# A tuned adaLN attention, liquid scan and expert kernel on one core: the zero-padded `CD` matrix and the high part of `nl` move from ACT to DVE

## The chip, the cores and the metric

The kernel runs on one core of a Trainium2 chip. The time is the device time of one execution in microseconds (us). A core has a matmul engine (PE), three engines for elementwise work (DVE, ACT and POOL), and queues for transfers (SP among them). Each runs its own list of instructions in order, and they wait for one another through semaphores.

## The reference

All is float32. `x` is 64 sequences of 64 positions with 256 features. Three stages follow each other:

```python
# stage a, "cond": attention over x, H=16 heads of 64, one shared key and value head,
#   additive bias per head, causal and padding masks, one null key and value
# stage b, "attn": gated linear scan over the positions
xn   = rmsnorm(a_out, norm_w)
x_in, z = split(xn @ in_proj_w)                      # 512 each
x_in = silu(x_in)
a_mod = sigmoid(x_in @ A_proj_w + A_proj_b)          # decay, per position and channel
B_in, C_in = x_in @ B_proj_w, x_in @ C_proj_w        # 16 states
h_t  = a_mod_t[:, :, None] * sigmoid(A_base) * h_(t-1) + b_t[:, None, :] * x_t[:, :, None]
y_t  = einsum('bdn,bn->bd', h_t, c_t)
x    = x + a_out + ((y + D * x_in) * silu(z)) @ out_proj_w
# stage c, "cond2" and "ffn": attention with normalized q and k and a position bias,
#   then for each token the one of 8 experts (256 x 256) with the largest gate logit
x    = x + ffn(cond2(x))
```

## The kernel before

The 4096 tokens are cut into 32 tiles of 128 (two sequences each). A tile goes through stream a (attention), stream b (scan) and stream c (second attention and experts). The streams are software pipelined: the table `ORDER` writes out, for each engine, the sequence of steps of one iteration, as `stream.step@lag`; in iteration i the step works on tile i - lag. So one iteration works on stream a's parts of tiles i and i-1, the scan of tile i-2 (its end at i-3), and stream c of tiles i-3 and i-4. The same text orders fill, loop and drain; a step whose tile does not exist is left out.

Every engine has one counting semaphore for each stream. `RESULTS` names the results that a step counts (one for each instruction that signals), and `Progress.at(name, t)` gives the count at which that result of tile t is there. `TURNS` is the list of each PSUM bank's users in order: `b.gt@2>act.CD3` says that the bank's next user may begin when ACT's result `CD3` of that tile is done, since then `b.gt` has been read. `Banks.free` turns this into a wait.

The scan is computed within a tile without a loop over positions. Four levels of blocks (8 positions, then halves of 16, 32 and 64) each have an exponent matrix. The steps that matter here, with the engine in brackets:

- `b.a` (PE), `b.ae` (ACT, L1023), `b.ag` (DVE, L1294): exp of the decay's projection, then clipped and 1 added. `yT`, `nl` and `ae` are names of one buffer.
- `b.nl` (ACT, L1028 and L1029): the logarithm, twice from the same input: into `nl_hi`, whose type fp32r is float32 rounded for one-pass matmuls, and into `nl` in full float32, in place.
- `b.nh` (DVE, L1309): `nl_lo = nl - nl_hi`. With both parts, `b.E0` to `b.E3` (PE, L784) sum the exponents in two one-pass matmuls each.
- `b.BC` (DVE, L1317): the projections B and C of the tile, read from bank 0 and scaled into `Bt` and `Ct`; a level's 16 columns stand in their own stripe of 32.
- `b.gt` (PE, L769 and L770): both transposed into bank 7: rows 32 l to 32 l + 31 belong to level l.
- `b.BT` (ACT, L1034 and L1037): the left half is copied to `BTt`. Of the right half four copies of 32 rows each go into `CD[rows of l, l, :]`; `CD` is 128 x (4 x 128), and zero elsewhere, from a `memset` in the setup (L1514).
- `b.G` (PE, L775): `BTt` times `CD`, all four levels at once; `b.Gm` (DVE, L1323) masks the result; `b.m0` to `b.m3` (PE, L795) mix with it.

Around them stand steps of the other streams. On DVE, ahead of `b.nh`: `c.S0`, `c.S1` (L1213, scores from PSUM into `c_prob`) and `a.xn` (L1152). On POOL: `c.addb` (L1534, adds the bias to `c_prob`, waits for `c.S1`), directly followed by `c.addm` (L1543, adds the mask; it waits for `c.addb` and a mask that is there early), then `b.dx` (L1567) and `b.u0` to `b.u3` (L1574). On PE: `c.ex3`, `a.xt` (L632; bank 0, whose user before is `b.bc`, free at `dve.Ct`), `b.gt`, `b.E0`, `a.O0`, `a.O1` (L707), `b.E1` (bank 7, whose user before is `b.gt`), `b.E2` (bank 2, whose user before is `a.O0`), `b.E3`, `b.G`. On ACT: `b.nl`, `a.PT0`, `a.PT1`, `b.BT`, `a.xnT`, `b.E0`, `a.O0`.

Of the kernel before, what the change touches and what calls it, by code (L numbers as in the profile page):

```python
# [28 lines left out]
P = 128  # L29
S = 64  # L30
BT = P // S
# [9 lines left out]
NLV = 4  # L41
LVW = 32
# [8 lines left out]
ALU = mybir.AluOpType  # L51
# [7 lines left out]
def constants():  # L59
# [36 lines left out]
    for name, a in parts.items():  # L96
# [20 lines left out]
        a.c@2 c.st2@4 b.xn@2 c.c@4 c.cl@4 b.yl@2 c.lg@4 b.x1@3 c.oh@4 b.xg@2 a.st@0 b.zg@2  # L117
        c.ac0@4 c.st@3 b.xi@2 c.mk@3 c.xn@3 a.S0@1 c.ac1@4 a.S1@1 c.kc@3 c.V@3 c.ks@3 b.zi@2
        c.ac2@4 c.ac3@4 b.xl@2 a.mx@1 a.sub@1 c.K@3 a.den@1 a.mk@0 c.ac4@4 c.qs@3 b.ag@2 c.S0@3
        c.S1@3 a.xn@0 b.nh@2 b.BC@2 c.ac5@4 c.ac6@4 c.mx@3 c.sub@3 b.Gm@2 c.den@3 c.ac7@4  # L120
        a.K@0 a.V@0 b.t0@2 b.t1@2 b.t2@2 b.t3@2 a.st2@1 c.out@4""",
    "pool": """
        b.y@3 b.resid@2 a.addm@1 c.qsq@3 a.norm@1 c.addb@3 c.addm@3 b.dx@2 b.u0@2 b.u1@2 b.u2@2
# [4 lines left out]

RESULTS = {
# [6 lines left out]
}  # L136

# [18 lines left out]
    6: """  # L156
        b.out@3>dve.x1 c.qs@3>dve.qs c.O0@3>act.O0 c.eb@4>dve.out""",
    7: """
        c.ct@4>dve.cl c.oT@4>act.oT b.xiT@2>dve.xl b.gt@2>act.CD3 b.E1@2>act.E1 b.m0@2>dve.t0""",
}  # L160
MLP_BANKS = (5, 6, 7)

# [102 lines left out]
def build(nc, x, out, ins, consts_dram, consts_at):  # L265
    NT = x.shape[0] * x.shape[1] // P
    ctx = ExitStack()
    with ctx:
# [102 lines left out]
        ae = nl  # L371
# [86 lines left out]
        mlp_act = Progress(sem("mlp_act"), [(name, 0) for name in MLP_ACT])  # L458
        mlp_pe = Progress(sem("mlp_pe"), [(name, 0) for name in MLP_PE])
        mlp_dma = sem("mlp_dma")  # L460
        cd_zeroed = sem("cd_zeroed")
        x_loaded, xres_loaded, out_stored = (Transfers(sem(name), name)
                                             for name in ("x_loaded", "xres_loaded", "out_stored"))
        A.bias_folded, C.bias_folded = sem("bias_folded_a"), sem("bias_folded_c")
# [147 lines left out]
        def _(pe):  # L612
# [109 lines left out]
            def scan():  # L722
# [48 lines left out]

                def G(t):
                    pe.wait_ge(*banks.free("b.G", t))
                    pe.wait_ge(*act.at("CD3", t))
                    pe.matmul(banks["b.G"][:, :], BTt[:, :], CD[:, :, :], start=True, stop=True)\  # L775
                      .then_inc(p.done("G"), 1)

# [113 lines left out]
        def _(act):  # L891
# [78 lines left out]
            def scan():  # L970
                p, a, dve, pool = B.pe, B.act, B.dve, B.pool

                def rms(t):
                    act.wait_ge(*A.dve.at("c", t))
                    act.wait_ge(*p.at("xt", t - 1))
                    act.activation(yn[:, :], A.c[:, :], ACT.Square, accum_out=ss[:, :])\
                       .then_inc(a.done("ss"), 1)
                    act.wait_ge(*a.at("ss", t))
                    act.activation(r_l[:, :], ss[:, :], ACT.Ln, scale=1.0 / D, bias=eps6[:, :])\
                       .then_inc(a.done("r_l"), 1)  # L980
                    act.wait_ge(*a.at("r_l", t))
                    act.wait_ge(*dve.at("xn", t - 1))
                    act.activation(r_ms[:, :], r_l[:, :], ACT.Exp, scale=-0.5).then_inc(a.done("r"), 1)

                def xnT(t):
                    act.wait_ge(*p.at("xt", t))
                    act.wait_ge(*p.at("z", t - 1))
                    act.copy(ynT[0][:, :, :], banks["b.xt"][:, 0:D]).then_inc(a.done("xnT"), 1)


                def exp_x(t):
                    act.wait_ge(*p.at("x", t))
                    act.wait_ge(*p.at("xiT", t - 1))
                    act.wait_ge(*pool.at("u3", t - 1))
                    act.activation(xe[:, :], banks["b.x"][:, :], ACT.Exp, scale=-1.0).then_inc(a.done("xe"), 1)

                def exp_z(t):
                    act.wait_ge(*p.at("z", t))
                    act.wait_ge(*pool.at("y", t - 1))
                    act.activation(ze[:, :], banks["b.z"][:, :], ACT.Exp, scale=-1.0).then_inc(a.done("ze"), 1)  # L1000

                def sig_x(t):
                    act.wait_ge(*dve.at("xg", t))
                    act.activation(xe[:, :], xe[:, :], ACT.Ln).then_inc(a.done("xl"), 1)
                    act.wait_ge(*a.at("xl", t))
                    act.activation(xs[:, :], xe[:, :], ACT.Exp, scale=-1.0).then_inc(a.done("xs"), 1)

                def sig_z(t):
                    act.wait_ge(*dve.at("zg", t))
                    act.activation(ze[:, :], ze[:, :], ACT.Ln).then_inc(a.done("zl"), 1)  # L1010
                    act.wait_ge(*a.at("zl", t))
                    act.activation(zs[:, :], ze[:, :], ACT.Exp, scale=-1.0).then_inc(a.done("zs"), 1)

                def xiT_(t):
                    act.wait_ge(*p.at("xiT", t))
                    act.wait_ge(*p.at("bc", t - 1))
                    act.copy(xiT[0][:, :, :], banks["b.xiT"][:, :]).then_inc(a.done("xiT"), 1)


                def exp_a(t):  # L1020
                    act.wait_ge(*p.at("a", t))
                    act.wait_ge(*p.at("out", t - 1))
                    act.activation(ae[:, :], banks["b.a"][:, :], ACT.Exp, scale=-1.0).then_inc(a.done("ae"), 1)  # L1023

                def log_a(t):
                    act.wait_ge(*dve.at("ag", t))
                    act.wait_ge(*p.at("E3", t - 1))
                    act.activation(nl_parts[0][:, :], ae[:, :], ACT.Ln).then_inc(a.done("nh"), 1)  # L1028
                    act.activation(nl[:, :], ae[:, :], ACT.Ln).then_inc(a.done("nl"), 1)  # L1029

                def BT_(t):
                    act.wait_ge(*p.at("gt", t))
                    act.wait_ge(*p.at("G", t - 1))
                    act.copy(BTt[:, :], banks["b.gt"][:, 0:P]).then_inc(a.done("BT"), 1)  # L1034
                    for l in range(NLV):
                        rows = slice(l * LVW, (l + 1) * LVW)
                        act.copy(CD[rows, l, :], banks["b.gt"][rows, P:2 * P]).then_inc(a.done(f"CD{l}"), 1)  # L1037

                def E0u_(t):
                    act.wait_ge(*p.at("E0", t))  # L1040
                    act.wait_ge(*pool.at("y0", t - 1))
                    act.activation(E0u[:, :], banks["b.E0"][:, :], ACT.Exp).then_inc(a.done("E0u"), 1)

                def E(l):
                    def run(t):
                        act.wait_ge(*p.at(f"E{l}", t))
                        act.wait_ge(*dve.at(f"t{l}", t - 1))
                        if l:
                            act.wait_ge(*pool.at(f"u{l}", t - 1))
                        act.activation(Ef[l][:, :], banks[f"b.E{l}"][:, :], ACT.Exp, scale=-1.0)\  # L1050
                           .then_inc(a.done(f"E{l}"), 1)
                    return run

                def yT_(t):
                    act.wait_ge(*p.at("yT", t))
                    act.wait_ge(*p.at("out", t - 1))
                    act.copy(yT[:, :, :], banks["b.yT"][:, :]).then_inc(a.done("yT"), 1)

                return {"rms": rms, "xnT": xnT, "xe": exp_x, "ze": exp_z, "xs": sig_x, "zs": sig_z, "xiT": xiT_,
                        "ae": exp_a, "nl": log_a, "BT": BT_, "E0u": E0u_, "yT": yT_}\  # L1060
                    | {f"E{l}": E(l) for l in range(NLV)}
# [26 lines left out]
            def setup_bc():  # L1088
# [17 lines left out]
                for layer in range(2):  # L1106
# [10 lines left out]
                    act.activation(mh[3], mh[3], ACT.Ln).then_inc(mlp_act.done(f"l{layer}"), 1)  # L1117
                    act.wait_ge(*mlp_act.at(f"l{layer}", 0))
                    act.activation(mh[3], mh[3], ACT.Exp, scale=-1.0).then_inc(mlp_act.done(f"s{layer}"), 1)
                act.wait_ge(cd_zeroed, 1)  # L1120

            iterations(act, "act", {"a": attention(A), "b": scan(), "c": attention(C) | experts()},
                       before={0: setup_a, 2: setup_bc})
# [3 lines left out]
        def _(dve):  # L1127
# [140 lines left out]
            def scan():  # L1268
# [37 lines left out]
                def nh(t):  # L1306
                    dve.wait_ge(*act.at("nl", t))
                    dve.wait_ge(*p.at("E3", t - 1))
                    dve.tensor_tensor(nl_parts[1][:, :], nl[:, :], nl_parts[0][:, :].bitcast(F32), ALU.subtract)\  # L1309
                       .then_inc(d.done("nl"), 1)  # L1310

                def BC(t):
                    dve.wait_ge(*p.at("bc", t))
                    dve.wait_ge(*p.at("gt", t - 1))
                    for n, (dst, table, mark) in enumerate(((Bt, lam_b, "Bt"), (Ct, lam_c, "Ct"))):
                        src = banks["b.bc"][:, n * NST:(n + 1) * NST].unsqueeze(1).broadcast_to([P, NLV, NST])
                        dve.tensor_tensor(dst[:, :, 0:NST], src, table[:, :, :], ALU.mult)\  # L1317
                           .then_inc(d.done(mark), 1)

                def Gm_(t):  # L1320
                    dve.wait_ge(*p.at("G", t))
# [13 lines left out]
                def x1_(t):  # L1335
# [4 lines left out]
                       .then_inc(d.done("x1"), 1)  # L1340

                return {"xn": xn, "xg": xg, "zg": zg, "xi": xi_, "zi": zi_, "ag": ag, "BC": BC,
                        "nh": nh, "yl": low("yl", "b.xt", ynT), "xl": low("xl", "b.xiT", xiT), 
                        "Gm": Gm_, "x1": x1_} | {f"t{l}": mix(l) for l in range(NLV)}

            def experts():
# [163 lines left out]
            def setup_bc():  # L1510
                setup_b()
                setup_c()
                setup_mlp()
                dve.memset(CD[:, :, :], 0.0).then_inc(cd_zeroed, 1)  # L1514
                setup_experts()

            iterations(dve, "dve", {"a": attention(A), "b": scan(), "c": attention(C) | experts()},
# [132 lines left out]
```

## Time and profile before

| | |
|---|---|
| three runs | 1921.49, 1924.13, 1929.18 us, median 1924.13 |
| the profiled execution | 1921.49 us, of which 1919.7 us are the span of the trace |
| PE busy | 1751.2 us (91%) |
| DVE busy | 1276.9 us (67%) |
| POOL busy | 893.5 us (47%) |
| ACT busy | 807.7 us (42%) |
| granted TensorE clock, mean | 0.966 of full speed |

The profile has a page with sums and views of the trace: timelines (start, duration, instruction, idle time ahead of it and who ended it), waits by engine, groups of instructions with their mean duration, and stretches with busy times and the granted clock (1.00 is 2.4 GHz, 0.50 is 1.2 GHz). "Idle before" in brackets names the instruction whose end released the engine. A duration of an instruction counts also the time in which it had been issued and could not proceed. `bank` is any of the eight PSUM banks; buffer numbers are left out, so `u` is any of the four.

### The profile page before, as it was taken

The page shows a single profiled execution, that of the slowest core. Times are in us where ns is not written, and L with a number is a line of the kernel's source. Part 1 is how long each engine was busy: PE and PEld are TensorE (multiplying, and loading weights), DVE is VectorE, ACT ScalarE, POOL GpSimd, SP SyncE. Part 2 cuts the span into 40 slices and gives each one's busy share as a digit, 9 for nine tenths or more (in the row PEclk, how much of TensorE's full clock was granted, in tenths as well). Part 3 has the DMA queues.
Part 4 walks back from the last instruction along what each step waited for, and adds up shares of the span by engine and source line. Part 5 has one row for each costly group of instructions (what it writes and reads, how often), then busy time and mean ns, then how long its engine had stood idle before and what let it go on. Part 6 is the DMA issues. An engine that isn't in the chain of part 4 may idle for free.

```text
span 1919.7 us, 37680 instructions
## 1 busy us (share of the span) xinstructions
PE 1751.2 (91%) x11407; PEld 1373.9 (72%) x11407; DVE 1276.9 (67%) x2684; ACT 807.7 (42%) x1943; POOL 893.5 (47%) x552
## 2 busy tenths in 40 slices
PE   2378999999999999999999999999999999999875
PEld 1256777777777777777777777778777777787644
DVE  3555766777777667777776667777766677776542
ACT  1134344444444444444444444444444444444321
POOL 1025445555544445555444555554445555544341
PEclk9678999999999999999999999999999999999986
DMA  7110000000000000000000000000000000000000
GB/s 210 53 25 6 2 10 10 9 9 5 4 9 9 9 9 9 9 6 3 9 9 9 9 9 9 6 2 9 9 9 9 9 9 7 1 9 7 6 4 5
DMA packets 40185, 26.52 MB, mean 14 GB/s; under 512 B 19786, under 2 KB 38226, under 8 KB 40148
## 3 DMA queue, kind: packets, MB, share of 16 engines
q1 hardware_dynamic: 40148, 26.05, 5.4%
q8 instruction: 20, 0.33, 0.1%
q14 instruction: 17, 0.14, 0.0%
HBM read 21.33 MB, written 4.71 MB: 14 GB/s over the span
## 4 chain that ended last, share of the span: by engine, by line
PE 86%; DVE 4%; issue 3%; ACT 3%; POOL 2%; SPq 2%; DMA 0%; POOLq 0%; DVEq 0%; ACTq 0%
PE bank L715 12%; PE bank L661 12%; PE bank L618 8%; PE bank L620 7%; PE bank L619 7%; PE bank L683 6%; PE bank L795 6%; PE bank L707 4%; PE bank L696 3%; PE bank L810 3%; PE bank L671 3%; PE bank L784 3%; PE bank L644 2%; PE bank L639 2%; SPq L448 2%
## 5 line engine op out<-in xcount | busy, mean ns | idle before, releaser
L1543 POOL TENSOR_TENSOR a_prob<-a_prob,a_mask 128x1024 f32<-128x1024 f32 x32 | 76.2, 2382 | 264.5 <-DVE a_prob L1209 264.5
L1582 POOL TENSOR_TENSOR y<-y,u 128x512 f32<-128x512 f32 x128 | 162.4, 1269 | 54.1 <-DVE u L1331 49.1
L1331 DVE TENSOR_TENSOR u<-bank,Ef 128x512 f32<-128x512 f32 x128 | 88.5, 691 | 135.8 <-PE bank L795 135.8
L1529 POOL TENSOR_TENSOR c_prob<-c_qT 128x1024 f32<-128x1024 f32 x32 | 82.3, 2573 | 160.4 <-ACT c_qT L926 160.4
L1562 POOL TENSOR_TENSOR resid<-xres,a_c 128x256 f32<-128x256 f32 x32 | 23.6, 738 | 267.8 <-DVE x L1339 215.5
L661 PE MATMUL bank<-a_xnT,a_wq 128*128 128x128 f32 x1024 | 129.2, 281 | 10.2 <-DVE gate_w_lo L1417 10.2
L795 PE MATMUL bank<-u,Gm 128*128 128x512 f32 x256 | 130.9, 613 | 7.8 <-DVE Gm L1323 4.5
L661 PEld LDWEIGHTS bank<-a_xnT,a_wq 128*128 128x128 f32 x1024 | 126.0, 198 | 13.3 <-issue 10.4
L1574 POOL TENSOR_TENSOR u<-xe,Ef 128x512 f32<-128x512 f32 x96 | 122.8, 1294 | 0.0
L715 PE MATMUL bank<-c_wo,c_prob 128*128 128x256 f32 x512 | 121.4, 391 | 0.0
L715 PE MATMUL bank<-a_wo,a_prob 128*128 128x256 f32 x512 | 119.1, 386 | 1.7 <-ACT Ef L1050 1.7
L661 PE MATMUL bank<-c_xnT,c_wq 128*128 128x128 f32 x1024 | 119.6, 275 | 0.0
L661 PEld LDWEIGHTS bank<-c_xnT,c_wq 128*128 128x128 f32 x1024 | 116.9, 192 | 0.0
L618 PE MATMUL bank<-w_e_hi,cT_hi 128*128 128x512 f32 x256 | 114.6, 448 | 0.7 <-ACT c_qT L926 0.7
L715 PEld LDWEIGHTS bank<-c_wo,c_prob 128*128 128x128 f32 x512 | 96.3, 193 | 23.7 <-issue 10.0
L1534 POOL TENSOR_TENSOR c_prob<-c_prob,c_bias 128x1024 f32<-128x1024 f32 x32 | 80.7, 2520 | 58.3 <-DVE c_prob L1213 58.3
L1549 POOL TENSOR_TENSOR a_prob<-a_prob,a_rden 128x1024 f32<-128x1024 f32 x32 | 61.4, 1918 | 98.0 <-DVE a_mask L1227 95.3
L949 ACT COPY c_qT<-bank 128x512 f32<-128x512 f32 x64 | 34.5, 589 | 172.4 <-PE bank L696 172.4
L715 PEld LDWEIGHTS bank<-a_wo,a_prob 128*128 128x128 f32 x512 | 94.6, 190 | 16.2 <-ACT Ef L1050 2.5
L620 PE MATMUL bank<-w_e_hi,cT_lo 128*128 128x512 f32 x256 | 102.2, 399 | 0.0
L619 PE MATMUL bank<-w_e_lo,cT_hi 128*128 128x512 f32 x256 | 101.8, 398 | 0.0
L1309 DVE TENSOR_TENSOR nl_lo<-yT,nl_hi 128x512 fp32r<-128x512 f32 x32 | 86.9, 2717 | 0.0
(289 smaller groups left out, 4658.1 us busy)
## 6 DMA issues: line engine op xcount, KB each, us to landing
a_xin<-in_x SPq DMA_DIRECT2D x32, 128.0 KB, 2.6
xres<-in_x SPq DMA_DIRECT2D x32, 128.0 KB, 2.5
out<-acc SPq DMA_DIRECT2D x32, 128.0 KB, 1.7
a_wq<-in_L_cond_Wq SPq DMA_DIRECT2D x1, 1024.0 KB, 5.0
a_wo<-in_L_cond_Wo SPq DMA_DIRECT2D x1, 1024.0 KB, 7.0
c_wq<-in_L_cond_Wq SPq DMA_DIRECT2D x1, 1024.0 KB
c_wo<-in_L_cond_Wout SPq DMA_DIRECT2D x1, 1024.0 KB
u<-in_L_ffn_expert_w SPq DMA_DIRECT2D x3, 256.0 KB, 3.9
```

The source lines that it names most:

```text
L618: pe.matmul(out, lhs[0][:, k, :], rhs[0], start=first, stop=False)
L619: pe.matmul(out, lhs[0][:, k, :], rhs[1], start=False, stop=False)
L620: return pe.matmul(out, lhs[1][:, k, :], rhs[0], start=False, stop=last)
L661: mm = pe.matmul(bank(f"q{half}")[:, m * P:(m + 1) * P], X.wq[:, k, hp * P:(hp + 1) * P], X.xnT[:, k, :], start=k == 0, stop=k == KD - 1)
L683: mm = pe.matmul(bank(f"S{half}")[b * S:(b + 1) * S, m * P:(m + 1) * P], X.qT[:, 4 * half + m, b * S:(b + 1) * S], X.K[:, b, :], start=Tru ...
L715: mm = pe.matmul(bank("W")[:, 0:D], X.OT[:, hp, :], X.wo[:, hp, :], start=hp == 0, stop=hp == HP - 1)
L795: pe.matmul(banks[f"b.m{l}"][:, :], Gm[:, l, :], u[l][:, :], start=True, stop=True).then_inc(p.done(f"m{l}"), 1)
L1309: dve.tensor_tensor(nl_parts[1][:, :], nl[:, :], nl_parts[0][:, :].bitcast(F32), ALU.subtract)\
L1331: dve.tensor_tensor(tm[l][:, :], banks[f"b.m{l}"][:, :], Ef[l][:, :], ALU.mult)\
L1529: pool.tensor_tensor(qsq[:, :, :], X.qT[:, :, :], X.qT[:, :, :], ALU.mult)\
L1574: pool.tensor_tensor(u[l][:, :], xi[:, :], (E0u if l == 0 else Ef[l])[:, :], ALU.mult)\
L1582: pool.tensor_tensor(y[:, :], y[:, :], tm[l][:, :], ALU.add).then_inc(g.done(f"y{l}"), 1)
```

## The change

Two pieces of ACT's work are done on DVE.

First, `b.nl` computes the logarithm once, into `nl`. `b.nh` on DVE makes `nl_hi` as a copy of `nl` with a change of type, waits for it, and subtracts as before.

Second, the four copies into `CD` and the `memset` go. A new DVE step `b.CD`, between `c.ac6` and `c.mx`, multiplies the right half of bank 7, broadcast over the levels, by the constant table `level_rows` (1 where row // 32 is the level, else 0), and so writes all of `CD`, zeros too, in one instruction. `b.G` waits for DVE instead of ACT, and bank 7 is given on by DVE's `CD`.

```diff
 ORDER["dve"]:
-        c.S1@3 a.xn@0 b.nh@2 b.BC@2 c.ac5@4 c.ac6@4 c.mx@3 c.sub@3 b.Gm@2 c.den@3 c.ac7@4
+        c.S1@3 a.xn@0 b.nh@2 b.BC@2 c.ac5@4 c.ac6@4 b.CD@2 c.mx@3 c.sub@3 b.Gm@2 c.den@3 c.ac7@4
 RESULTS["act"]:
-            "qr": "qr_l qr", "rstd2": "rstd2_l rstd2", "nl": "nh nl", "BT": "BT CD0 CD1 CD2 CD3"},
+            "qr": "qr_l qr", "rstd2": "rstd2_l rstd2"},
 RESULTS["dve"]:
-            "BC": "Bt Ct", "nh": "nl",
+            "BC": "Bt Ct", "nh": "nh nl",
 TURNS[7]:
-        c.ct@4>dve.cl c.oT@4>act.oT b.xiT@2>dve.xl b.gt@2>act.CD3 b.E1@2>act.E1 b.m0@2>dve.t0""",
+        c.ct@4>dve.cl c.oT@4>act.oT b.xiT@2>dve.xl b.gt@2>dve.CD b.E1@2>act.E1 b.m0@2>dve.t0""",
 PE, G(t):
-                    pe.wait_ge(*act.at("CD3", t))
+                    pe.wait_ge(*dve.at("CD", t))
 ACT, log_a(t):
                     act.wait_ge(*dve.at("ag", t))
-                    act.wait_ge(*p.at("E3", t - 1))
-                    act.activation(nl_parts[0][:, :], ae[:, :], ACT.Ln).then_inc(a.done("nh"), 1)
                     act.activation(nl[:, :], ae[:, :], ACT.Ln).then_inc(a.done("nl"), 1)
 ACT, BT_(t):
                     act.copy(BTt[:, :], banks["b.gt"][:, 0:P]).then_inc(a.done("BT"), 1)
-                    for l in range(NLV):
-                        rows = slice(l * LVW, (l + 1) * LVW)
-                        act.copy(CD[rows, l, :], banks["b.gt"][rows, P:2 * P]).then_inc(a.done(f"CD{l}"), 1)
 ACT, end of the setup:
-                act.wait_ge(cd_zeroed, 1)
 DVE, nh(t):
                     dve.wait_ge(*act.at("nl", t))
                     dve.wait_ge(*p.at("E3", t - 1))
+                    dve.tensor_copy(nl_parts[0][:, :], nl[:, :]).then_inc(d.done("nh"), 1)
+                    dve.wait_ge(*d.at("nh", t))
                     dve.tensor_tensor(nl_parts[1][:, :], nl[:, :], nl_parts[0][:, :].bitcast(F32), ALU.subtract)\
                        .then_inc(d.done("nl"), 1)
 DVE, new:
+                def CD_(t):
+                    dve.wait_ge(*act.at("BT", t))
+                    dve.wait_ge(*p.at("G", t - 1))
+                    dve.tensor_tensor(CD[:, :, :],
+                                      banks["b.gt"][:, P:2 * P].unsqueeze(1).broadcast_to([P, NLV, P]),
+                                      const("level_rows").unsqueeze(2).broadcast_to([P, NLV, P]), ALU.mult)\
+                       .then_inc(d.done("CD"), 1)
 DVE, setup:
-                dve.memset(CD[:, :, :], 0.0).then_inc(cd_zeroed, 1)
```

## Rows read from the trace of the kernel before

**Rows 1.** The page: busy us of the engines; a group's busy us, mean ns

```profile
PE 1751.2 (91%) x11407; PEld 1373.9 (72%) x11407; DVE 1276.9 (67%) x2684; ACT 807.7 (42%) x1943; POOL 893.5 (47%) x552
...
L1309 DVE TENSOR_TENSOR nl_lo<-yT,nl_hi 128x512 fp32r<-128x512 f32 x32 | 86.9, 2717 | 0.0
```

**Rows 2.** Waits of PE, 300 to 1700 us: total us, times, longest

```profile
PE bank L632 <- DVE Ct L1317: 26.2, 25, 1.1
PE bank L784 <- ACT a_prob L956: 4.4, 25, 0.2
```

**Rows 3.** Timeline of DVE, 892 to 899 us: start, us, instruction, idle before and releaser

```profile
892.67 0.40 DVE L1152 TENSOR_SCALAR a_xn<-a_xin,a_mv,a_rstd 128x256 f32<-128x256 f32 x1
892.99 2.89 DVE L1309 TENSOR_TENSOR nl_lo<-yT,nl_hi 128x512 fp32r<-128x512 f32 x1
...
895.94 0.21 DVE L1317 TENSOR_TENSOR Ct<-bank,lam_c 128x64 f32<-128x64 f32 x1
...
898.14 1.22 DVE L1220 TENSOR_REDUCE c_mx<-c_prob 128x16 f32<-128x1024 f32 x1 [1.08 <-POOL c_prob L1543]
```

**Rows 4.** Timeline of POOL, 892 to 899 us

```profile
892.83 2.50 POOL L1534 TENSOR_TENSOR c_prob<-c_prob,c_bias 128x1024 f32<-128x1024 f32 x1 [1.56 <-DVE c_prob L1213]
895.41 2.70 POOL L1543 TENSOR_TENSOR c_prob<-c_prob,c_mask 128x1024 f32<-128x1024 f32 x1
```

**Rows 5.** Timeline of PE, 894.5 to 901 us

```profile
896.21 0.44 PE L632 MATMUL bank<-consts,a_xn 128*128 128x128 f32 x2 [1.06 <-DVE Ct L1317]
```

**Rows 6.** Timeline of POOL, 1772 to 1778 us

```profile
1772.48 2.37 POOL L1543 TENSOR_TENSOR c_prob<-c_prob,c_mask 128x1024 f32<-128x1024 f32 x1 [0.46 <-PE bank L784]
```

**Rows 7.** Lines L1309 and L1029, whole span: ns minimum/median/maximum, first and last start

```profile
L1309 DVE TENSOR_TENSOR nl_lo<-yT,nl_hi x32: 684/2891/2901, 126.4 to 1822.0; 128x512 fp32r<-128x512 f32 x32
...
L1029 ACT ACTIVATE yT<-yT x32: 612/615/617, 125.1 to 1820.6; 128x512 f32<-128x512 f32 x32
```

**Rows 8.** Groups of DVE, 300 to 1700 us: busy us, mean ns; and line L1294

```profile
L1232 DVE TENSOR_TENSOR c_prob<-c_prob,c_mx 128x1024 f32<-128x1024 f32 x25 | 30.6, 1225 | 0.9
...
L1323 DVE TENSOR_TENSOR Gm<-bank,consts 128x512 f32<-128x512 f32 x26 | 18.0, 692 | 28.6 <-PE bank L775 28.6
...
L1278 DVE TENSOR_SCALAR xe<-xe 128x512 f32<-128x512 f32 x26 | 11.1, 427 | 6.9 <-ACT xe L995 6.9
...
L1294 DVE TENSOR_SCALAR yT<-yT x25: 1729/1732/1739, 342.0 to 1656.8; 128x512 f32<-128x512 f32 x25
```

**Rows 9.** Timeline of ACT, 896 to 901 us

```profile
896.97 0.27 ACT L1034 COPY BTt<-bank 128x128 f32<-128x128 f32 x1 [2.54 <-PE bank L770]
897.13 1.10 ACT L1037 COPY CD<-bank 32x128 f32<-32x128 f32 x4
```

**Rows 10.** Groups of DVE in the setup, 62 to 72 us: busy us, mean ns

```profile
L1410 DVE CAST w_a_hi<-c_prob 128x512 fp32r<-128x512 f32 x2 | 0.8, 420 | 0.0
```

**Rows 11.** Timeline of all engines, 1826 to 1833 us

```profile
1828.65 1.26 POOL L1574 TENSOR_TENSOR u<-xe,u 128x512 f32<-128x512 f32 x1
1828.76 1.18 DVE L1222 TENSOR_SCALAR c_mx<-c_mx 128x16 f32<-128x16 f32 x1
1829.87 3.48 POOL L1574 TENSOR_TENSOR u<-xe,Ef 128x512 f32<-128x512 f32 x2
...
1829.98 2.24 DVE L1232 TENSOR_TENSOR c_prob<-c_prob,c_mx 128x1024 f32<-128x1024 f32 x1
...
1832.92 1.19 PE L795 MATMUL bank<-u,Gm 128*128 128x512 f32 x1 [4.54 <-DVE Gm L1323]
```

**Rows 12.** Timeline of PE, 115 to 118.6 us

```profile
117.44 0.47 PE L618 MATMUL bank<-w_a_hi,xiT_hi 128*128 128x512 f32 x1 [2.08 <-DVE xiT_lo L1302]
```

**Rows 13.** Stretches: us, busy time of each engine, granted clock, DMA share, GB/s

```profile
117.60:121.00 3.40, 3.40 (x9) 2.70 (x9) 2.29 (x3) 0.22 (x1) 1.01 (x1) 0.53 0.02 5
...
1828.00:1838.00 10.00, 5.00 (x9) 1.85 (x9) 7.77 (x10) 2.25 (x4) 8.21 (x6) 0.67 0.00 1
233.07:1711.56 1478.49, 1444.05 (x9620) 1138.25 (x9618) 1051.02 (x2188) 674.01 (x1620) 747.90 (x460) 1.00 0.03 8
```

More of the change, by code:

```diff
@@ L460, in build @@
         mlp_dma = sem("mlp_dma")
-        cd_zeroed = sem("cd_zeroed")
         x_loaded, xres_loaded, out_stored = (Transfers(sem(name), name)
@@ L1342, in scan @@
                 return {"xn": xn, "xg": xg, "zg": zg, "xi": xi_, "zi": zi_, "ag": ag, "BC": BC,
-                        "nh": nh, "yl": low("yl", "b.xt", ynT), "xl": low("xl", "b.xiT", xiT),
+                        "nh": nh, "yl": low("yl", "b.xt", ynT), "xl": low("xl", "b.xiT", xiT), "CD": CD_,
                         "Gm": Gm_, "x1": x1_} | {f"t{l}": mix(l) for l in range(NLV)}
```

## The prediction

> **What bounds the kernel now.** I read the page's busy shares first, then the waits of PE, then one steady iteration in the timelines of all engines. PE is busy 91% of the span [rows 1]. In the 25 iterations between 300 and 1700 us it waits for other engines at two places only: 26.2 us, 1.06 us an iteration, for `Ct` from DVE, and 4.4 us, 0.18 us an iteration, for ACT to empty bank 2 (`a.O0`) ahead of `b.E2` [rows 2]. One iteration lasts 54.78 us: `b.ag` (L1294) starts 25 times from 342.0 to 1656.8 [rows 8], and 1314.8 / 24 = 54.78. So PE sets the time, and whatever delays PE by 1 us in each iteration costs some 30 us.
>
> Where do these 1.06 us come from? `c.ex3` ends at 895.2 and PE then stands until 896.21, because `a.xt` needs bank 0, which `b.BC` on DVE must have read [rows 5]. DVE is late with `b.BC` since `b.nh` (L1309) stands ahead of it and takes 2.89 us [rows 3]. The same instruction takes 0.684 us at its quickest [rows 7]. What stretches it is POOL: `c.addb` runs 892.83 to 895.33 [rows 4], and `nl_lo`, issued at 892.99, ends 0.55 us after it, at 895.88. The next POOL instruction, `c.addm`, is issued at 895.41 and takes 2.70 us where it takes 2.37 beside nothing [rows 4, 6]: now POOL waits, for DVE's end. The two engines shut each other out, one whole instruction at a time. It holds for one-input instructions too: a `TENSOR_SCALAR` of 128x512 from SBUF to SBUF takes 0.427 us at L1278, where POOL is idle, and 1.732 us at L1294, which is issued beside `a.norm` [rows 8].
>
> **What the change takes away.** On ACT the second `Ln` (0.61 us, x32) and the four copies into `CD` (1.10 us an iteration) go [rows 7, 9]. ACT is not what PE waits for, except for the 0.18 us: `CD` ends at 898.23 and the copies of `a.xnT`, `b.E0` and `a.O0` queue behind it. With 1.1 us less ahead of them, that wait goes: -0.18 us an iteration. PE then waits there for nothing; the next that could be late there is `b.Gm`, which ends some 3.7 us ahead of `b.m0`. `nl` is ready 0.5 us earlier, which brings nothing: DVE is busy with `c.S1` and `a.xn` until 893.07 [rows 3]. The `memset` of `CD` in the setup and its semaphore are 0.5 us once, under other setup work; I take 0.
>
> **What `CD` costs on DVE.** One instruction over 128x512 with one input in PSUM and one in SBUF. The nearest row is L1323, the same shape and sources: 0.692 us [rows 8]. L1323 runs beside POOL's `u` and is not stretched. The new instruction stands between `c.ac6` and `c.mx`. Counted from the end of `Ct`, `BT` ends 1.09 us later [rows 9] and `CD` 1.85 us later; ACT's last copy ended 2.08 us after it, and DVE stood idle 1.08 us there ahead of `c.mx` [rows 3]. So it fits the idle time and even frees bank 7 for `b.E1` a little sooner. Behind it on DVE wait `c.mx` and `c.sub`, and for these ACT's `c.prob`; they lose nothing against PE, as `c.addm` will have ended long before. Cost 0; without that cover 0.69 us.
>
> **What the copy costs.** `nl_hi` becomes a DVE copy, `nl_lo` a subtraction that waits for it. The trace has that copy's kind in the setup: `CAST` 128x512 to fp32r, 0.420 us [rows 10]. That is much quicker than the subtraction's 0.684 us for the same width and as quick as L1278's `TENSOR_SCALAR` (0.427), the kind that L1294 shows being shut out; it seems to read and write along two ways at once. So I expect the copy to be shut out as well: issued at 893.0, held by `c.addb`, ended at 895.88 - 0.684 + 0.41 = 895.6.
>
> The point is what follows. `c.addm` is issued at 895.41, while the copy still runs; the subtraction cannot be issued before about 895.65, since it waits for the copy. Who gets in? The drain shows exactly this pattern: `c.mx`'s second instruction (128x16) is issued at 1828.76 beside POOL's `u` of 1828.65, is held until 1829.94, and the `c.sub` that waits for it is then held again by POOL's next `u`, 2.24 us [rows 11] against 1.225 in the steady part [rows 8]. A waiting POOL instruction goes in between two dependent DVE instructions. So `c.addm` runs 895.47 to 897.84 (2.37 us), and `nl_lo` ends 0.55 us after it, at 898.39 instead of 895.88: **+2.51 us** an iteration for `b.BC`, and as PE already waits there, for PE. Bounds: nothing is added if the copy is not held (it then ends under `c.addb`), +0.41 us if DVE keeps its turn until the subtraction is done, +2.84 if `c.addm` takes 2.70 us as now.
>
> The rule behind it is in the Trainium skill, "SBUF — State Buffer", section "Who interferes with whom": DVE and GpSimd share one port pair, the lock on it lasts a whole instruction, and copies and casts between SBUF operands in a two-port mode take it, as do two-input instructions with both inputs in SBUF. By it the copy alone would already be a fight for the pair, and the sum would be the same +2.51; the trace agrees for L1294 (1.732 against 0.427 us).
>
> How often: `nl_lo` takes 2.89 us in the 29 iterations in which stream c has a `c.addb` and stream a an `a.xn` ahead of it. All 32 sum to 86.9 us [rows 1], so the other three (tile 0 and the last two) have 3.1 us between them. There the copy meets POOL too, in fill and drain, where PE is not full: +2 us together, at most 6.
>
> 29 x (2.51 - 0.18) = 67.6 us.
>
> **What the longer gap does to PE's clock.** PE's gap grows from 1.06 to about 3.6 us. In the steady part the granted clock is 1.00, the 2.4 GHz level, all the time [rows 13]. In the fill a gap of 2.08 us [rows 12] is followed by the stretch 117.6 to 121.0 with 0.53: the 1.2 GHz level for nearly all of 3.4 us [rows 13]. After the gap of 4.54 us in the drain the clock is 0.67 over ten microseconds [rows 11, 13]. Both gaps of over 2 us shown here are followed by the lower level; those of 1.06 us in the steady part are not. So I expect one such fall in most iterations: 3.4 us at 0.53 lose 1.6 us of work, taken 0.94 times: **+1.5 us**. Bounds: 0 if it never falls, 10 x 0.33 = 3.3 us if each fall is like that of the drain. 29 x 1.5 = 43.5 us.
>
> **The sum.** The profiled execution took 1921.5 us, 1.8 of it outside the span of 1919.7. 1921.5 + 67.6 + 2 + 43.5 = 2034.6. The median of the three runs is 1924.1, 2.6 above the profiled one; I say 2036.
>
> **Rivals.**
> 1. Port lost, clock kept: 1921.5 + 67.6 + 2 = 1991. For it: the columns just ahead of the gap are dense (`c.ex3`), and the clock never fell beside 1.06 us. Against it: the 2.08 us row. Chance 0.18.
> 2. Port lost, two falls' worth of slow clock an iteration: 1991 + 29 x 3.3 = 2087. Chance 0.05.
> 3. The copy takes no port that POOL holds. It ends at 893.4 under `c.addb`; the subtraction is held until the same 895.88 as now, and only the 0.18 us remain: 1921.5 - 29 x 0.18 = 1916, no measurable change. It decides at one point: whether the copy's row is 0.42 us or 2.6 us long. Against it stands its pace [rows 10] and L1294's row [rows 8]. This is the case on the other side: not slower. Chance 0.08.
> 4. DVE keeps its turn for the subtraction, ahead of the waiting `c.addm`: + 29 x (0.41 - 0.18) = 1928, no measurable change. Against it rows 11. Chance 0.05.
> 5. The copy gets in before `c.addb` and the subtraction with it, as in the next to last iteration, where `nl_lo` took 0.69: the wait of 1.06 us goes too, 1921.5 - 29 x (1.06 + 0.18) = 1885. It would need DVE free before 892.83, but `a.xn` sits there until 893.07. Chance 0.03.
>
> **How the numbers follow.** The forecast (port lost, one fall in most iterations) has 0.58, its own range is 2015 to 2060; 0.03 is left for something between 1935 and 1980. A change under 0.5% (10 us) can hardly be told from none. Faster by more: rival 5, 0.03. Within 0.5%: rivals 3 and 4, 0.13. Slower: the rest, 0.84. The range that holds it 8 times in 10 takes the forecast and rivals 1 and 2: 1980 to 2090.
>
> **What would show it.** In the changed profile: the copy on DVE about 2.6 us long and right behind it `nl_lo` at about 2.8 us, with `c.addm` between them; PE's wait for `Ct` near 3.6 us; PE's wait for ACT `a_prob` gone; steady iterations near 58.6 us; the granted clock of the steady part under 1.00, near 0.97. Wrong are: the port step, if the copy is 0.42 us long; the order step, if `nl_lo` is 0.69 us long behind a long copy; the clock step, if the steady clock stays 1.00; and the cover of `CD`, if PE waits for it ahead of `b.E1` or `b.G`.

## The result, and the profile after

The change makes the kernel slower: 2015.49 us (median of four runs, 2013.9 to 2020.76) against 1924.45 us (four runs, 1921.49 to 1929.18), a ratio of 1.0479 with a 95% interval of 1.0461 to 1.0496. I had said 2036. The profiled execution of the changed kernel took 2020.76 us, 5 above its median, with a span of 2019.5.

The page of the changed kernel, first the busy shares, then the group of `a.xt`, the first PE step that needs bank 0 (count, busy us and mean ns, idle before it and who ended it):

```profile
PE 1784.0 (88%) x11407; PEld 1401.7 (69%) x11407; DVE 1371.0 (68%) x2747; ACT 766.1 (38%) x1783; POOL 890.6 (44%) x552
...
L631 PE MATMUL bank<-consts,a_xn 128*128 128x128 f32 x64 | 20.3, 417 | 128.5 <-DVE Ct L1312 101.2
```

DVE is busy 94 us more than before [rows 1], ACT 42 us less. That is not the loss: in `a.xt`'s row PE has stood 101 us for DVE's `Ct`. The waits of PE, 300 to 1700 us, answer to [rows 2]:

```profile
PE bank L631 <- DVE Ct L1312: 84.5, 24, 3.6
```

84.5 us in 24 iterations are 3.52 us each, where there were 1.06; the wait for ACT in [rows 2] is gone. DVE's timeline around it, 821 to 832 us, answers to [rows 3]:

```profile
821.89 0.40 DVE L1145 TENSOR_SCALAR a_xn<-a_xin,a_mv,a_rstd 128x256 f32<-128x256 f32 x1
822.21 2.63 DVE L1302 CAST nl_hi<-yT 128x512 fp32r<-128x512 f32 x1
824.87 2.71 DVE L1304 TENSOR_TENSOR nl_lo<-yT,nl_hi 128x512 fp32r<-128x512 f32 x1
...
827.64 0.21 DVE L1312 TENSOR_TENSOR Ct<-bank,lam_c 128x64 f32<-128x64 f32 x1
...
829.51 0.69 DVE L1318 TENSOR_TENSOR CD<-bank,consts 128x512 f32<-128x512 f32 x1 [0.75 <-ACT BTt L1031]
830.12 1.21 DVE L1213 TENSOR_REDUCE c_mx<-c_prob 128x16 f32<-128x1024 f32 x1
```

and POOL's to [rows 4]:

```profile
822.05 2.50 POOL L1536 TENSOR_TENSOR c_prob<-c_prob,c_bias 128x1024 f32<-128x1024 f32 x1 [1.56 <-DVE c_prob L1206]
824.63 2.40 POOL L1545 TENSOR_TENSOR c_prob<-c_prob,c_mask 128x1024 f32<-128x1024 f32 x1
827.00 1.72 POOL L1569 TENSOR_TENSOR y<-xe,d_row 128x512 f32<-128x512 f32 x1
```

Read them against each other. The copy is issued at 822.21 beside `c.addb` (822.05 to 824.55) and ends at 824.84: 2.63 us for what takes 0.42 in [rows 10]. `c.addm` was issued at 824.63, before the copy's end. The subtraction is issued at 824.87, 30 ns after the copy, and ends at 827.58, 0.55 us after `c.addm`'s 827.03. `CD` takes 0.69 us; `c.addm` is over when `c.mx` comes, so nothing is lost there. PE's row answers to [rows 5], 3.55 us instead of 1.06:

```profile
827.90 0.69 PE L631 MATMUL bank<-consts,a_xn 128*128 128x128 f32 x2 [3.55 <-DVE Ct L1312]
```

Of the clock these stretches tell (the clock is the third number from the right); the first is the steady part and answers to the last of [rows 13]:

```profile
239.91:1812.09 1572.18, 1475.36 (x9616) 1165.01 (x9616) 1133.11 (x2243) 638.75 (x1485) 745.30 (x460) 0.97 0.03 7
...
824.40:827.20 2.80, 0.00 (x0) 0.00 (x0) 2.77 (x2) 0.00 (x0) 2.72 (x3) 1.00 0.00 0
827.20:830.60 3.40, 2.69 (x8) 1.99 (x9) 2.61 (x7) 1.14 (x3) 1.52 (x1) 0.50 0.00 0
996.30:1056.00 59.70, 56.08 (x358) 43.85 (x357) 41.97 (x85) 23.84 (x55) 27.52 (x18) 0.94 0.03 7
```

The steady mean is 0.97. In the iteration shown above, the clock still stands at 1.00 while PE is idle, falls to the 1.2 GHz level at 827.2, 0.7 us before PE resumes, and is back at 830.6. All 27 iterations from 239.91 to 1812.09 have such a fall, and in the one from 996.30 it is twice as long (0.94 over 59.70 us). They take 58.23 us on average instead of 54.78.

### The profile page after: what moved, and what is told of

It is laid out like the page before. It is cut to its first block, busy times and chain, and to the rows that moved or that the text cites. A ratio compares the mean times of both kernels' runs of the same rounds, so it can differ in the third digit from the quotient of the medians.

```text
span 2019.5 us, 37635 instructions
## 1 busy us (share of the span) xinstructions
PE 1784.0 (88%) x11407; PEld 1401.7 (69%) x11407; DVE 1371.0 (68%) x2747; ACT 766.1 (38%) x1783; POOL 890.6 (44%) x552
## 4 chain that ended last, share of the span: by engine, by line
PE 71%; DVE 15%; issue 9%; POOL 2%; SPq 2%; DVEq 1%; ACT 1%; DMA 0%; POOLq 0%; ACTq 0%
PE bank L714 11%; PE bank L660 9%; PE bank L706 7%; PE bank L794 6%; PE bank L617 5%; PE bank L619 4%; PE bank L618 4%; PE bank L682 4%; DVE nl_hi L1302 4%; PE bank L783 3%; PE bank L809 3%; PE bank L643 2%; PE bank L638 2%; PE bank L695 2%; SPq L448 2%
## 5 line engine op out<-in xcount | busy, mean ns | idle before, releaser
L631 PE MATMUL bank<-consts,a_xn 128*128 128x128 f32 x64 | 20.3, 417 | 128.5 <-DVE Ct L1312 101.2
L631 PEld LDWEIGHTS bank<-consts,a_xn 128*128 128x128 f32 x64 | 8.8, 191 | 141.3 <-DVE Ct L1312 114.0
```

## Experiments

None of the twelve leaves out part of the computation. Ratios are to the kernel before, run on the same chip, with their 95% interval.

**The two halves, each alone.** `e1_cd_only` keeps both logarithms on ACT:

```diff
+                    act.activation(nl_parts[0][:, :], ae[:, :], ACT.Ln).then_inc(a.done("nh"), 1)
                     act.activation(nl[:, :], ae[:, :], ACT.Ln).then_inc(a.done("nl"), 1)
...
-                    dve.tensor_copy(nl_parts[0][:, :], nl[:, :]).then_inc(d.done("nh"), 1)
-                    dve.wait_ge(*d.at("nh", t))
```

> Only the CD half of the change: CD is written by one DVE instruction, nl_hi and nl are still two logarithms on ACT. Port theory (the copy and POOL's c.addm make the loss): nl_lo stays at 2.89 us, PE's wait for Ct at 1.06 us, the clock of the steady part at 1.00; only the 0.18 us of waiting for ACT go, so about 1919 us, ratio 0.997. Rival (more work on DVE costs time wherever it is): CD's 0.69 us are added to each iteration, 29 x 0.69 = 20 us, about 1944 us, ratio 1.010.

1910.67 us, ratio 0.9938 (0.9921 to 0.9955). Its waits of PE, 300 to 1700 us, name DVE alone:

```profile
PE bank L631 <- DVE Ct L1312: 26.1, 25, 1.1
```

its groups of DVE there (busy us, mean ns):

```profile
L1304 DVE TENSOR_TENSOR nl_lo<-yT,nl_hi 128x512 fp32r<-128x512 f32 x25 | 72.3, 2893 | 0.0
...
L1318 DVE TENSOR_TENSOR CD<-bank,consts 128x512 f32<-128x512 f32 x25 | 17.3, 692 | 7.4 <-ACT BTt L1033 7.4
```

and line `b.ag`, one instance in each iteration (minimum/median/maximum ns, first and last start):

```profile
L1289 DVE TENSOR_SCALAR yT<-yT x25: 1728/1730/1734, 342.0 to 1646.1; 128x512 f32<-128x512 f32 x25
```

`nl_lo` is as long as before and `CD` costs 0.69 us of DVE that nobody waits for: an iteration takes (1646.1 - 342.0) / 24 = 54.34 us, 0.44 less. So this half is a gain, over twice the 0.18 us that I had read from the view of the waits. PE's timeline at `b.E2` shows where the rest is, first of the kernel before, then of `e1_cd_only`:

```profile
899.18 0.40 PE L784 MATMUL bank<-nl_lo,sums 128*128 128x512 f32 x1
899.76 0.50 PE L784 MATMUL bank<-nl_hi,sums 128*128 128x512 f32 x1 [0.18 <-ACT a_prob L956]
900.09 0.39 PE L784 MATMUL bank<-nl_lo,sums 128*128 128x512 f32 x1
```

```profile
894.80 0.39 PE L783 MATMUL bank<-nl_lo,sums 128*128 128x512 f32 x1
895.03 0.40 PE L783 MATMUL bank<-nl_hi,sums 128*128 128x512 f32 x1
895.27 0.39 PE L783 MATMUL bank<-nl_lo,sums 128*128 128x512 f32 x1
```

In the kernel before 0.91 us pass from the start of the first of these matmuls to that of the third, in `e1_cd_only` 0.47: the difference is the whole 0.44. Without a wait, a matmul starts before its predecessor's row ends (every 0.23 us, rows of 0.39), and the view counts only the 0.18 us between the rows; the overlap that is lost costs too.

`e2_copy_only` is the other half: the kernel before with the two DVE lines above added and ACT's first logarithm taken out.

> Only the other half: nl_hi is a DVE copy of nl, CD is still written by four ACT copies. Port theory: copy 2.63 us, nl_lo 2.71 us, PE's wait for Ct 3.55 us, steady clock 0.97, so the time of the full change, about 2015 us, ratio 1.048 (up to 3 us more, as ACT is slower to free bank 2). Rival (more work on DVE): the copy's own 0.41 us, 29 x 0.41 = 12 us, about 1936 us, ratio 1.006.

2020.47 us, ratio 1.0504 (1.0479 to 1.0529). Groups of DVE:

```profile
L1307 DVE CAST nl_hi<-yT 128x512 fp32r<-128x512 f32 x25 | 65.7, 2627 | 0.0
L1309 DVE TENSOR_TENSOR nl_lo<-yT,nl_hi 128x512 fp32r<-128x512 f32 x24 | 65.0, 2709 | 0.8
```

and its wait of PE:

```profile
PE bank L632 <- DVE Ct L1317: 84.4, 24, 3.5
```

The whole loss is in this half; the copy's own 0.41 us would have been 12 us, and it is 98 (2020.47 against the 1922.36 us of the kernel before in the same comparison).

**What gets in between.** `e3_dx_between` is the changed kernel with POOL's order

```diff
-        b.y@3 b.resid@2 a.addm@1 c.qsq@3 a.norm@1 c.addb@3 c.addm@3 b.dx@2 b.u0@2
+        b.y@3 b.resid@2 a.addm@1 c.qsq@3 a.norm@1 c.addb@3 b.dx@2 c.addm@3 b.u0@2
```

> The changed kernel with POOL's order c.addb, b.dx, c.addm in place of c.addb, c.addm, b.dx. DVE's work is the same. Order theory (a POOL instruction that already waits gets in between the copy and the subtraction): it is now b.dx of 1.27 us instead of c.addm of 2.37 us, so nl_lo's row shrinks from 2.71 to about 1.6 us, PE's wait for Ct from 3.55 to about 2.45 us, and the time falls by 29 x 1.1 = 32 us to about 1984 us (ratio 1.031); about 1957 us (1.017) if the clock then stays up in all iterations. Rival (the subtraction is slow behind the copy for a reason of its own, or DVE's load makes the loss): nl_lo 2.71 us and 2015 us, ratio 1.048.

1979.75 us, ratio 1.0296 (1.0273 to 1.0319). The group of `nl_lo`, and PE's wait:

```profile
L1304 DVE TENSOR_TENSOR nl_lo<-yT,nl_hi 128x512 fp32r<-128x512 f32 x25 | 40.8, 1634 | 0.9
```

```profile
PE bank L631 <- DVE Ct L1312: 61.1, 25, 2.5
```

`nl_lo` is 1.08 us shorter, which is close to the 1.09 us between the two POOL instructions where nothing holds them (2.37 and 1.28); DVE's own list is the same. One iteration, POOL's `b.dx` and DVE's `nl_lo`:

```profile
866.88 1.44 POOL L1569 TENSOR_TENSOR y<-xe,d_row 128x512 f32<-128x512 f32 x1
867.24 1.63 DVE L1304 TENSOR_TENSOR nl_lo<-yT,nl_hi 128x512 fp32r<-128x512 f32 x1
```

`nl_lo` ends 0.55 us after `b.dx`, as it ended 0.55 us after `c.addm` in the changed kernel. PE's wait is 2.44 us. The clock now falls in some iterations only, two of which stand side by side:

```profile
349.73:407.16 57.43, 54.93 (x362) 42.88 (x360) 41.00 (x86) 23.86 (x55) 28.04 (x18) 0.97 0.03 8
407.16:462.89 55.73, 53.20 (x362) 42.24 (x358) 41.96 (x85) 23.75 (x55) 28.50 (x18) 1.00 0.03 7
```

55.73 us without a fall, 57.43 with one. 16 of the 27 steady iterations have one.

`e9_addm_waits` keeps POOL's order and makes `c.addm` wait for `nl_lo`:

```diff
                         pool.wait_ge(*g.at("addb", t))
+                        pool.wait_ge(*B.dve.at("nl", t + 1))
```

> The changed kernel with one more wait on POOL: c.addm waits for nl_lo of this iteration, so it can't get in between the copy and the subtraction. DVE's instructions are those of the change. Order theory: the copy stays at 2.6 us (held by c.addb), nl_lo is back at 0.69 us, Ct is late by the copy's own 0.41 us only: PE's wait for Ct is about 1.5 us, no fall of the clock, an iteration takes 54.34 (CD on DVE alone) + 0.41 = 54.75 us, which is the kernel before's 54.78: ratio 0.999, give or take 0.003. Rival (without c.addm the subtraction is slow all the same, or c.mx behind the later c.addm holds PE up): ratio over 1.01.

1933.82 us, ratio 1.0066 (1.0044 to 1.0087): with this one wait 0.7% is left of a loss of 4.8%. Groups of DVE and waits of PE:

```profile
L1302 DVE CAST nl_hi<-yT 128x512 fp32r<-128x512 f32 x25 | 65.6, 2626 | 0.0
...
L1215 DVE TENSOR_SCALAR c_mx<-c_mx 128x16 f32<-128x16 f32 x26 | 32.3, 1243 | 0.9
...
L1304 DVE TENSOR_TENSOR nl_lo<-yT,nl_hi 128x512 fp32r<-128x512 f32 x25 | 17.3, 693 | 0.9
```

```profile
PE bank L631 <- DVE Ct L1312: 38.1, 25, 1.5
PE bank L695 <- POOL c_prob L1552: 8.3, 26, 0.4
```

`nl_lo` is 0.693 us behind the same long copy, PE waits 1.52 us for it, and the clock never falls in the steady part. The ratio is above what I expected: PE also waits 0.32 us for `c.norm`, since `c.mx` comes later by the wait of `c.addm`, and its second instruction of 0.17 us has become 1.24, issued beside POOL's `u0`. This is the same thing at another place.

**What it is that is shut out.** `e4_psum_after` writes the logarithm into PSUM bank 7, which is free then, and DVE reads it there:

```diff
-                    act.activation(nl[:, :], ae[:, :], ACT.Ln).then_inc(a.done("nl"), 1)
+                    act.activation(banks["b.xiT"][:, :], ae[:, :], ACT.Ln).then_inc(a.done("nl"), 1)
...
-                    dve.tensor_copy(nl_parts[0][:, :], nl[:, :]).then_inc(d.done("nh"), 1)
+                    dve.tensor_copy(nl_parts[0][:, :], banks["b.xiT"][:, :]).then_inc(d.done("nh"), 1)
```

and the subtraction reads the bank in place of `nl` too.

> The changed kernel, but ACT writes the logarithm into PSUM bank 7, which is free at that time, and the copy and the subtraction read it from there. So the copy has no input in SBUF and the subtraction one. Port theory (two-way SBUF operands are what shuts DVE and POOL out of each other): copy and nl_lo take about 0.65 to 0.69 us each beside c.addb, Ct is there before c.ex3 ends, PE's waits of 1.06 us and 0.18 us are both gone, the clock stays at 1.00: 1924 - 29 x 1.24 = 1888 us, ratio 0.981. Rival (DVE's added instructions and their order make the loss, whatever they read): the time stays over that of the kernel before, near 2015 us.

1908.35 us, ratio 0.9919 (0.9887 to 0.9951). Groups of DVE:

```profile
L1225 DVE TENSOR_TENSOR c_prob<-c_prob,c_mx 128x1024 f32<-128x1024 f32 x26 | 58.4, 2245 | 0.9
...
L1215 DVE TENSOR_SCALAR c_mx<-c_mx 128x16 f32<-128x16 f32 x26 | 31.9, 1225 | 0.9
...
L1304 DVE TENSOR_TENSOR nl_lo<-bank,nl_hi 128x512 fp32r<-128x512 f32 x25 | 17.3, 692 | 0.9
...
L1302 DVE CAST nl_hi<-bank 128x512 fp32r<-128x512 f32 x25 | 16.9, 676 | 0.0
```

Copy and subtraction, the same work in the same places beside the same `c.addb`, take 0.676 and 0.692 us instead of 2.63 and 2.71. By itself a copy from PSUM is slower than the 0.42 us of [rows 10], but the two together now take 1.37 us where they took 5.34, a quarter. The Trainium skill has this in "SBUF — State Buffer", section "Who interferes with whom": a DVE instruction with at most one SBUF input and outside the two-port modes stays clear of GpSimd. The runs agree with it for both instructions (2.63 to 0.68 us, 2.71 to 0.69 us).

But the gain is half of what I expected. PE now waits elsewhere, as its waits between 300 and 1700 us show:

```profile
PE bank L695 <- POOL c_prob L1551: 11.5, 26, 0.6
PE bank L714 <- ACT Ef L1044: 7.8, 25, 0.3
```

0.44 us an iteration for `c.norm` and 0.31 for ACT. In the groups above `c.mx`'s second instruction (128x16) takes 1.225 us and `c.sub` 2.245 instead of 1.225 [rows 8]: with PE earlier, both are issued beside POOL's `u`.

`e5_psum_before` moves nothing and lets only the kernel before's subtraction read PSUM (the first edit, and the subtraction's operand); `e6_psum_cd` adds the `CD` half to it.

> The kernel before with one thing changed: ACT's second logarithm goes into PSUM bank 7 (free then), and DVE subtracts from there. No work is moved. Port theory: nl_lo, now with one SBUF input, takes 0.69 us beside c.addb instead of 2.89, Ct is ready before c.ex3 ends, and PE's wait of 1.06 us goes. But the run before this one showed what follows: with PE earlier, c.mx's second instruction and c.sub fall beside POOL's u and are held, and PE waits 0.44 us for c.norm and 0.31 us for ACT. So the gain is 1.06 less some 0.75: 0.3 to 0.5 us an iteration, 1908 to 1915 us, ratio 0.994. Rival (DVE's load or the order of its steps holds PE up, not the shut-out): nothing changes, 1.000.

> As the run before it in this list, and CD written by one DVE instruction as in the changed kernel; ACT keeps both logarithms. By the port theory nl_lo takes 0.69 us and the waits for Ct are gone; by e4_psum_after the rest of the wait moves to c.norm and ACT. It differs from e4_psum_after by 0.68 us less on DVE ahead of Ct and 0.6 us more on ACT, neither of which PE waits for: the same 1908 us, ratio 0.992. If DVE's load matters, it is faster than e4_psum_after by up to 29 x 0.68 = 20 us.

1906.26 us, ratio 0.9905 (0.9890 to 0.9920), and 1908.44 us, 0.9918 (0.9904 to 0.9931): no difference between them, nor to `e4_psum_after`. In `e5_psum_before` `nl_lo` takes 0.678 us instead of 2.89, with all the work where it was. All three take 54.2 us an iteration, as `b.ag`'s line in `e5_psum_before` shows, (1697.8 - 343.0) / 25 = 54.19:

```profile
L1294 DVE TENSOR_SCALAR yT<-yT x26: 1727/1729/1732, 343.0 to 1697.8; 128x512 f32<-128x512 f32 x26
```

So DVE's load does not matter here; PE now waits for `c.norm` and ACT in all three.

**The price of lateness itself.** `e7_delay_244` and `e8_delay_122` are the kernel before with two, or one, more DVE instructions ahead of `b.BC`:

```diff
                 def BC(t):
+                    dve.tensor_reduce(filler[0][:, :], w_out[:, :, :], AX_X, ALU.add)
+                    dve.tensor_reduce(filler[1][:, :], w_out[:, :, :], AX_X, ALU.add)
```

> The kernel before with two additional reductions of a constant 128x1024 tensor on DVE between b.nh and b.BC, 1.22 us each, one input, nothing else changed. It measures the price of b.BC being late by itself. Theory (the whole loss is Ct being 2.5 us later, through PE's gap and its clock): PE's wait for Ct is 3.50 us, the clock falls in every steady iteration to a mean of 0.97, and the time is that of the copy alone, 2015 to 2022 us, ratio 1.050. Rival (the lateness itself costs 2.44 us an iteration and the clock is not part of it): 1922 + 29 x 2.44 = 1993 us, ratio 1.037.

> The same with one reduction: Ct is 1.22 us later. Without any fall of the clock: 1922 + 29 x 1.22 = 1957 us, ratio 1.018. With a gap of 2.28 us, a little under the 2.45 us of e3_dx_between, where the clock fell in some 18 of 28 iterations at 1.68 us each, I expect falls in a part of the iterations, 0 to 18: 1957 to 1987 us. If the clock never falls, the price of a gap is not in proportion to its length.

2023.69 us, ratio 1.0518 (1.0502 to 1.0534), and 1976.59 us, 1.0277 (1.0262 to 1.0293). `e7_delay_244`, PE's wait, one of its iterations and the steady rest:

```profile
PE bank L633 <- DVE Ct L1320: 78.2, 24, 3.3
```

```profile
297.52:354.67 57.15, 53.75 (x362) 42.24 (x360) 41.14 (x85) 24.94 (x60) 27.19 (x18) 1.00 0.03 8
472.54:1700.00 1227.46, 1154.80 (x7532) 912.01 (x7528) 870.39 (x1751) 529.09 (x1266) 579.27 (x360) 0.97 0.03 7
```

`e8_delay_122`, PE's wait and two neighbouring iterations:

```profile
PE bank L633 <- DVE Ct L1319: 53.3, 25, 2.1
```

```profile
349.52:406.74 57.22, 55.00 (x361) 42.86 (x358) 39.77 (x85) 25.19 (x60) 27.34 (x18) 0.97 0.03 8
406.74:462.63 55.89, 53.51 (x360) 42.16 (x358) 39.97 (x83) 24.96 (x60) 27.25 (x18) 1.00 0.03 7
```

With no copy and no `CD` on DVE, a late `Ct` alone costs about what the change costs. The two reductions make PE's wait 2.2 us longer (3.26 instead of 1.05), and the one iteration without a fall takes 57.15 us; 26 of 27 have one and take 58.1 on average. With one reduction 15 of 27 have one: 55.85 us without, 57.13 with. So 1.08 us more of waiting (2.13 instead of 1.05) cost 1.8 on average.

**A version that beats both.** `e10_psum_cd_u0` is `e6_psum_cd` with one more wait on POOL; `e11_psum_cd_u0_dx` also has `b.dx` ahead of `c.addb`; `e12_psum_before_u0_dx` has both on `e5_psum_before`.

```diff
                         pool.wait_ge(*act.at("E0u" if l == 0 else f"E{l}", t))
+                        if l == 0:
+                            pool.wait_ge(*C.dve.at("sub", t - 1))
```

> e6_psum_cd with one more wait on POOL: b.u0 waits for c.sub, so that u0 and u1 can't hold c.mx's second instruction (1.2 us instead of 0.17) and c.sub (2.25 us instead of 1.23). If this second shut-out is what makes PE wait 0.44 us for c.norm, that wait goes, c.norm starts 1 us earlier or more, and an iteration falls from 54.19 to some 53.8 us: 1924 - 29 x 1.0 = 1895 us, ratio 0.985. Rival: POOL's u, later by 1.5 us, holds up c.norm or b.m0, and nothing is won: 0.992 or more.

> As the run before it, and b.dx stands ahead of c.addb in POOL's order, where POOL is idle for 1.56 us. c.mx is no longer issued beside b.dx and POOL reaches u0 free; if POOL's chain still sets c.norm, this wins up to 0.3 us an iteration more (1887 us, ratio 0.981); if not, the same as without it.

> The same two POOL edits on e5_psum_before, where ACT keeps the four copies into CD. If the CD half of the change is worth what e1_cd_only shows (0.44 us an iteration) once PE no longer waits elsewhere, this is slower than the run before it by up to 13 us; if that gain was only the order on ACT ahead of a.O0, which another wait now covers, the two are equal.

1868.87 us, ratio 0.9735 (0.9709 to 0.9761); 1869.83 us, 0.9730 (0.9702 to 0.9757); 1884.71 us, 0.9807 (0.9781 to 0.9832). Groups of DVE in `e10_psum_cd_u0`, and its line `b.ag`:

```profile
L1227 DVE TENSOR_TENSOR c_prob<-c_prob,c_mx 128x1024 f32<-128x1024 f32 x26 | 31.9, 1225 | 0.9
...
L1217 DVE TENSOR_SCALAR c_mx<-c_mx 128x16 f32<-128x16 f32 x26 | 4.5, 174 | 0.9
```

```profile
L1289 DVE TENSOR_SCALAR yT<-yT x26: 1729/1731/1733, 341.4 to 1666.3; 128x512 f32<-128x512 f32 x26
```

Both instructions are back at their own length, and an iteration takes (1666.3 - 341.4) / 25 = 53.0 us, with no wait of PE for another engine left between 300 and 1700 us. That is more than I expected (54.19 to 53.0 instead of to 53.8): the wait for ACT is gone too, and as in `e1_cd_only` the gain of 1.2 us is more than the 0.44 + 0.31 us that the view had shown. Moving `b.dx` adds nothing. `e12_psum_before_u0_dx` takes 53.51 us against the 53.0 of `e11_psum_cd_u0_dx`, so the `CD` half is worth 0.5 us an iteration, much as in `e1_cd_only`; in `e12_psum_before_u0_dx` PE's wait for ACT (6.3 us in 26 iterations) is the only one left. Between `e5_psum_before` and `e6_psum_cd`, where PE waits for `c.norm`, the same half gained nothing.

## Why the prediction held, and where it was off

**The port step** held. The copy took 2.63 us (I had 2.6), and reading from PSUM it took 0.68. **The order step** held: `c.addm` in between made `nl_lo` 2.71 us, `Ct` 2.48 us later (I had 2.51), and the two runs that change only who may get in between give 1.63 and 0.69 us.

**`CD` at no cost** held (0.69 us, nobody waits). **The gain on ACT** was mis-sized: I took -0.18 us an iteration from the view of the waits, `e1_cd_only` measured -0.44. The view gives only the idle time between two rows, and PE also loses the overlap of its matmuls at that place.

**The clock step** held in kind: 27 of 27 steady iterations fall, mean 0.97. Its size: 58.23 - (54.34 + 2.48) = 1.4 us are left for it, where I had 1.5. `e7_delay_244` gives 58.1 - 57.15 = 0.9 (from its single iteration without a fall), `e8_delay_122` 1.3, `e3_dx_between` 1.7. I took 1.6 us of lost work for each fall; in the iteration shown, 0.7 us of the fall lies inside the gap, where PE has nothing to lose. An estimate from this is half of 3.4 - 0.7, 1.35 us. An earlier iteration of the changed kernel agrees:

```profile
414.77:473.26 58.49, 54.88 (x358) 43.00 (x357) 41.95 (x85) 23.77 (x55) 27.50 (x18) 0.97 0.04 7
420.40:421.00 0.60, 0.55 (x5) 0.50 (x5) 0.56 (x2) 0.00 (x0) 0.60 (x1) 1.00 0.00 0
```

PE's gap is 3.54 us there as well, but PE has resumed at 420.45, and the clock falls only at 421.0. All of the fall then slows matmuls, and the iteration takes 58.49 us, against 58.03 in the one shown above. Why the fall's place in the iteration moves was not tested.

The sum by iteration is 2.48 - 0.44 + 1.4 = 3.45 us against my 3.83: most of it the gain on ACT. 27 such iterations make 93.7 of the 99.8 us between the two spans; the rest comes in the first ones (+6.8), the end gives 0.7 back. I had counted 29 iterations and 2 us for fill and drain, which comes to much the same. Against the medians, which are 91 us apart, the miss is larger: the profiled execution of the kernel before lies 3 us below its median, and that of the changed kernel 5 us above. So 2015.49 lies at the very edge of the 2015 to 2060 that I gave the forecast itself.

The rivals: the clock kept (1991 us) fell with the 0.97; two falls' worth in each iteration (2087 us) with 26 of 27 falls of 3.4 us; the copy ahead of `c.addb` (1885 us) with its issue at 822.21, after 822.05; no port (1916 us) and DVE keeping its turn (1928 us) fell with the copy's row and with `nl_lo`'s. The latter is in effect what `e9_addm_waits` builds, at 1933.82.

## What to carry to other kernels

A step moved to DVE costs more than its duration when it has a form that POOL and DVE shut each other out of and POOL's next instruction is already waiting: between two dependent DVE instructions POOL got in here, whole. Look for such pairs where DVE is late already, and either let them read PSUM, or make POOL's next instruction wait for the second of the pair. And price a longer gap of PE by more than its length, since the clock may fall after it.

## What had not been expected

- The clock fell behind shorter gaps than I had thought: with waits of 2.1 us it fell in 15 of the 27 steady iterations, of 2.45 us in 16, of 3.3 us in 26, and of 3.5 us in all; with 1.06 and 1.5 us it never fell.
- A DVE instruction of 0.17 us, 128x16, is held for 1.05 us by POOL's `u`, and costs the one behind it another 1.02 us. A wait of one POOL step on DVE was worth 1.2 us an iteration (54.19 to 53.0 us).
- The changed kernel, `e2_copy_only` and `e7_delay_244` all settle at 58.03 us an iteration after some 10 iterations, though their gaps and the work around them differ. Why is open.
